# A new timetable for the side work of three engines inside the batches of an attention layer

### Which function is being tuned?

```python
x = L0_attn_hidden_states                       # (8, 512, 512) f32
x = x + layernorm(attention(layernorm(x)))      # 32 heads of 16, softmax over 512 keys, 4 projections with biases
x = x + layernorm(ffn(layernorm(x)))            # 512 -> 1536 -> 512
# ffn:
wq   = w.astype(float8_e4m3fn).astype(f32)      # for gate, up and down weights
gate = silu((x @ gate_wq) * gate_scale); up = (x @ up_wq) * up_scale
out  = ((gate * up) @ down_wq) * down_scale
```

### What was edited?

It sets other steps for the x transposes, the normalisation of x on ScalarE, the statistics of y on VectorE, and the five stages of a weight job. The last two stages of a batch's fifth job now fall into the first steps of the next batch (`job_at` takes step numbers of 32 and more). The second half of the magic number (max, then multiply) is done by GpSimd ahead of its add. GpSimd's last sum of a job (`weight_round`) stands at the start of a step in place of its end. On GpSimd the normalisation of a context, the moments of y and one reciprocal move by one step, the second residual sum from step 28 to 26, and the sending of its rows from step 30 to 27 (not in the last batch).

```diff
-    XT_AT = (11, 12, 14, 16)
-    Y_STATS_AT = (8, 18, 19, 20)
+    XT_AT = (12, 14, 15, 16)
+    X_NORM_AT = (7, 9, 13, 14)
+    Y_STATS_AT = (8, 16, 18, 19)
...
     MAGIC_AT, SUM_AT, BIG_AT, ROUND_AT, STORE_AT = (
-        (0, 6, 10, 22, 26), (1, 7, 11, 23, 29), (2, 8, 12, 24, 30), (5, 9, 13, 25, 31), (6, 10, 14, 26, 31))
+        (0, 6, 10, 14, 26), (1, 7, 12, 15, 30), (4, 8, 13, 17, 31), (5, 9, 14, 18, 32), (6, 10, 15, 20, 33))
...
     def job_at(steps, b, n):
 
-        j = b * len(steps) + steps.index(n) if n in steps else len(jobs)
+        back, at = (1, n + STEPS) if n + STEPS in steps else (0, n)
+        j = (b - back) * len(steps) + steps.index(at) if at in steps and b >= back else len(jobs)
         return j if j < len(jobs) else None
...
-                if n == 30 and b:
+                if n == (30 if last else 27) and b:
                     send_rows(b, 2)
                     send_rows(b, 3)
...
         def weight_sum(j):
+            pool.wait_ge(power, j + 1)
+            pool.tensor_scalar(w_magic, w_magic, 2.0 ** -6, 1.5 * 2.0 ** 20, ALU.max, ALU.mult).then_inc(magic, 1)
             pool.wait_ge(magic, j + 1)
...
         def turn(b, last):
             for n in range(STEPS):
                 before = side_end(b, n - 1)
+                j = job_at(ROUND_AT, b, n)
+                if j is not None:
+                    weight_round(j)
                 if before and before[0][0] in "qk":
                     parts(before[1], before[0])
...
-                if n == 16:
+                if n == 17:
                     normalise(b * O, 0, side_at[("o", T - 1), b] + 1 if b else None)
-                if n == 21 and b:
+                if n == 20 and b:
                     moments("out", b - 1)
                     inverse_std("out", b - 1)
-                if n == 20:
+                if n == 21:
                     times_reciprocal(b * O + 1, 1)
-                if n == 21:
+                if n == 22:
                     normalise(b * O + 1, 1, None)
...
-                if n == (27 if last else 28) and b:
+                if n == (27 if last else 26) and b:
                     add_residual(b, 2)
                     add_residual(b, 3)
...
-                j = job_at(ROUND_AT, b, n)
-                if j is not None:
-                    weight_round(j)
...
-                    if j == 3 and inverted >= 0:
-                        invert_back(inverted)
+                    if j == 3 and turned >= 0:
+                        invert_back(turned)
...
-                if 7 <= n < 7 + T and not last:
-                    normalise("in", x_rows, xn_ready, b + 1, n - 7)
+                if n in X_NORM_AT and not last:
+                    normalise("in", x_rows, xn_ready, b + 1, X_NORM_AT.index(n))
...
-                    dve.wait_ge(power, j + 1)
-                    dve.tensor_scalar(w_magic, w_magic, 2.0 ** -6, 1.5 * 2.0 ** 20, ALU.max, ALU.mult).then_inc(magic, 1)
```

More of the change, by code:

```diff
@@ L885, in turn @@
                 inverted = {2: b * O - 1, 12 if last else 10: b * O, 20: b * O + 1, 28 if last else 26: b * O + 2}.get(n, -1)
-                refined = {3: b * O - 1, 13 if last else 11: b * O, 21: b * O + 1, 29 if last else 27: b * O + 2}.get(n, -1)
+                turned = {2: b * O - 1, 12 if last else 10: b * O, 21: b * O + 1, 28 if last else 26: b * O + 2}.get(n, -1)
+                refined = {3: b * O - 1, 13 if last else 11: b * O, 22: b * O + 1, 29 if last else 27: b * O + 2}.get(n, -1)
                 act.wait_ge(pv_done, PV0 + b * STEPS + n - 1)
```

### Where does the old version spend its time?

One profiled execution on the slowest core, in us unless ns is written; L12 is line 12 of the kernel. 1 busy time (PEld: TensorE's weight loads), 2 busy tenths in 40 slices (PEclk: granted clock), 3 DMA queues, 4 the chain that ended last, 5 costly groups with the idle time before them and its releaser, 6 DMA issues.

```text
span 1561.6 us, 23442 instructions
## 1 busy us (share of the span) xinstructions
PE 1481.1 (95%) x8304; PEld 570.0 (37%) x8304; DVE 1047.9 (67%) x1853; ACT 922.3 (59%) x1678; POOL 736.0 (47%) x747
## 2 busy tenths in 40 slices
PE   5999999999999999999999999799999999999996
PEld 2222222222222222222223222255555555555553
DVE  5888888788788788788788878632534525345243
ACT  4587878787787787787877877722222232222221
POOL 3263746665574664763854842543323323233232
PEclk9999999999999999999999999999999999999998
DMA  6232233333332332323232233512010210102010
GB/s 168 70 78 78 62 90 77 103 83 80 101 84 79 104 79 79 104 75 85 80 98 65 76 86 99 153 48 95 27 55 28 81 55 27 55 27 79 31 54 27
DMA packets 95532, 118.00 MB, mean 76 GB/s; under 512 B 23988, under 2 KB 54708, under 8 KB 95412
## 3 DMA queue, kind: packets, MB, share of 16 engines
q1 hardware_dynamic: 95416, 116.51, 26.1%
HBM read 52.45 MB, written 21.50 MB: 47 GB/s over the span
## 4 chain that ended last, share of the span: by engine, by line
PE 69%; POOL 12%; issue 6%; SPq 4%; DVE 4%; ACT 3%; DMA 2%; POOLq 0%; DVEq 0%; ACTq 0%
PE ring L1581 21%; PE side L1152 13%; PE down_sums L1595 11%; PE contexts L1236 9%; PE scores L1220 7%; PE maxima_scores L1197 4%; POOL qkT L706 2%; DVE maxima L998 2%; POOL y L698 2%; POOL denominators L664 1%; SPq L483 1%; POOL ctxT_high L674 1%; POOL qkT L704 1%; POOL ctx_raw L676 1%; POOL denominators L672 1%
## 5 line engine op out<-in xcount | busy, mean ns | idle before, releaser
L998 DVE TENSOR_REDUCE maxima<-maxima_scores 128x1 f32<-128x512 f32 x1024 | 654.0, 681 | 118.1 <-PE maxima_scores L1197 112.8
L890 ACT ACTIVATE probs<-scores 128x512 f32<-128x512 f32 x1024 | 553.7, 602 | 155.7 <-PE scores L1220 152.5
L1220 PE MATMUL scores<-q_stack,k_stack 64*128 64x512 f16 x1024 | 316.4, 382 | 33.0 <-ACT probs L890 23.4
L1197 PE MATMUL maxima_scores<-k_stack,q_stack 64*128 64x512 f16 x1024 | 319.5, 382 | 9.3 <-DVE maxima L998 6.0
L1431 POOL TENSOR_TENSOR fuse_low<-fuse,fuse_high 128x512 fp32r<-128x512 f32 x96 | 137.7, 1434 | 358.5 <-ACT fuse_high L1459 358.5
L1236 PE MATMUL contexts<-probs,v_around_ones 128*32 128x512 f32 x2048 | 273.6, 606 | 5.3 <-ACT ctx_raw L831 1.8
L1521 DVE SCALAR_TENSOR_TENSOR fuse<-ring,up_scale,gate 128x512 f32<-128x512 f32 x96 | 72.1, 751 | 302.3 <-PE ring L1581 287.5
L1459 ACT CAST fuse_high<-fuse 128x512 fp32r<-128x512 f32 x96 | 59.4, 619 | 259.0 <-PE down_sums L1595 235.2
L1220 PEld LDWEIGHTS scores<-q_stack,k_stack 64*128 64x128 f16 x1024 | 62.8, 94 | 354.6 <-ACT probs L890 256.1
L1595 PE MATMUL down_sums<-down_q,fuse_high 128*128 128x512 f32 x380 | 164.7, 434 | 0.0
L1595 PE MATMUL down_sums<-down_q,fuse_low 128*128 128x512 f32 x380 | 148.9, 392 | 0.0
(11 more groups left out here) (229 smaller groups left out, 2215.4 us busy)
## 6 DMA issues: line engine op xcount, KB each, us to landing
q_stack<-qkT SPq DMA_DIRECT2D x192, 64.0 KB, 2.0
k_stack<-qkT SPq DMA_DIRECT2D x192, 64.0 KB, 2.0
x_rows<-in_L_attn_hidden_states SPq DMA_DIRECT2D x8, 1024.0 KB, 5.5
x_residual<-in_L_attn_hidden_states SPq DMA_DIRECT2D x32, 256.0 KB, 3.1
middle_rows<-y SPq DMA_DIRECT2D x32, 256.0 KB, 3.3
x_rows_ffn<-middle_rows SPq DMA_DIRECT2D x8, 1024.0 KB, 5.6
x_residual_ffn<-middle_rows SPq DMA_DIRECT2D x8, 1024.0 KB, 7.9
out_rows<-y_ffn SPq DMA_DIRECT2D x32, 256.0 KB, 2.2
```

The source lines that it names most:

```text
L890: act.activation(probs[:, n % 2, j, :], work[(b * (GH * STEPS) + GH * n + j) % RING][:], ACT.Exp, scale=float(D) ** -0.5).then_inc(p_full, 1)
L998: dve.tensor_reduce(maxima[:, g % 2, at:at + 1], bank[:], AX.X, ALU.max).then_inc(rot_free, 1)
L1197: mm = pe.matmul(bank[:], q_st[half, s, qc * P:qc * P + P], k_st[half, s, :], start=True, stop=True)
L1220: mm = pe.matmul(work[i % RING][:], k_st[half, s, c * P:c * P + P], q_st[half, s, :], start=True, stop=True)
```

### How long did it take before?

| | before |
|---|---|
| time, median of 3 (lowest to highest) | 1567.02 us (1564.76 to 1567.43) |
| profiled execution, time / span | 1563.45 us / 1561.6 us |
| busy: PE, DVE, ACT, POOL | 1481.1, 1047.9, 922.3, 736.0 us |
| busy from 550 to 620 us: PE, DVE, ACT, POOL | 68.31, 59.48, 55.50, 38.30 us of 70.00 |
| busy from 690 to 760 us: PE, DVE, ACT, POOL | 68.21, 59.15, 56.65, 36.95 us of 70.00 |
| granted TensorE clock from 60 to 970 us | 1.00 of 2.4 GHz |

### What was expected?

The prediction took TensorE as the bound in the attention part, with about 30 us of waits to win. Its terms, -5 - 3.5 - 1.5 + 2.5 = -7.5 us, led from 1567.0 to 1559.5 us, range 1550 to 1567.

### Faster or slower?

Change in run time: +1.4%.

| | before | after |
|---|---|---|
| time, median (lowest to highest) | 1567.09 us (1564.76 to 1567.43, 4 runs) | 1588.1 us (1587.8 to 1591.29, 4 runs) |
| ratio to before | | 1.0142, 95% interval 1.0124 to 1.0159 |
| profiled execution, time / span | 1563.45 / 1561.6 us | 1591.29 / 1589.3 us |
| busy: PE, DVE, ACT, POOL | 1481.1, 1047.9, 922.3, 736.0 us | 1495.2, 1022.6, 923.2, 803.7 us |
| mean granted TensorE clock | 0.992 | 0.979 |

A forecast was written before the change was run, and what follows sets the result against it.

The forecast's parts named there:

- That sum moves two steps earlier, into idle time. I take 3.5 of the 5.3 us.: GpSimd's residual sum, ahead of the last splitting of k, moves earlier; TensorE's 5.3 us maxima-row waits shrink by 3.5 us.
- The strongest way to the other side: Same-step dependences hold VectorE about 1 us in 14 places, maxima banks run out: 1573 us; slower by over 0.2%: 0.14.
- ScalarE's overflow test: The test comes one to three steps after GpSimd's sum; of 11.8 us of ScalarE waits, 5 us are won back.
- -5 - 1.5 + 2.5: In us: overflow-test waits -5; VectorE losing 36 operations -1.5; VectorE's mask waiting for GpSimd's same-step sum +2.5.
- GpSimd's new operation: GpSimd gains 36 operations moved from VectorE, about 1040 ns each, 37 us, mostly into idle time.

### Why was the prediction wrong?

**Outcome.** The forecast was 1559.5 us, faster by 7.5 us. The kernel took 1588.1 us and is slower by 21 us. The sign was wrong.

**The step that failed: "That sum moves two steps earlier, into idle time. I take 3.5 of the 5.3 us."** The prediction saw GpSimd idle at step 26 and put the 2.5 us of the second residual sum there. It did not ask when the operands of the sum are there. SyncE issues their loads in its step 25, behind eight DMAs of some 0.6 us each and the maxima rows; in one batch they were issued at 527.35 us, 7.5 us after GpSimd had become free. GpSimd waited 63.9 us for them in six batches, where it hadn't waited at all before. Everything behind the sum in its list waited along: the reciprocal product, for which ScalarE waited 27.0 us with the exponentials behind it, and the splitting of q and k.

**The main cause, shown.** With the loads issued first in that step and nothing else changed, the kernel took 1551.8 us in place of 1588.1. So the late load cost 35 to 36 us, more than the whole loss; without it the change would have won 13 us. With the sum and the sending of its rows back at their old steps it took 1566.9 us. On the kernel before, the moved sum cost 8.6 us with its load late (1573.6 us) and won some 20 us with its load first (1546.1 us). The path: TensorE waited 24.8 us for the exponentials with the load late and 7.5 us with it first. With the product put ahead of the sum, the load still late, ScalarE's wait was gone (0.4 us), but the time fell only to 1580.5 us: the delay then reached TensorE by the splitting of q and k and the maxima rows, for which it waited 37.9 us.

**A price that was left out: the clock.** The prediction counted waits alone. A wait of 3.5 us in TensorE was followed by 4 us at a granted clock of 0.59. Of the 27.7 us between the two profiled spans 13.6 us are idle time of TensorE and 14.1 us are busy time that the same matmuls took more. Summed from 60 to 1060 us, (1 - granted clock) came to 24.6 us against 1.7 us before. That sum isn't a price by itself: with the residual sum back at its old step it was still 10.5 us, and there the kernel took only about 2 us more than before, with TensorE busy for 1481.6 us.

**The strongest way to the other side** was named as VectorE held by same-step dependences on GpSimd's last rounding sum, 1573 us. That did not occur: no wait of VectorE for that sum stands in the rows, and TensorE's waits for VectorE's maxima fell from 8.7 to 2.1 us.

**ScalarE's overflow test: the mechanism was right, but what it won was lost elsewhere.** The prediction took 5 us back for ScalarE's waits ahead of its overflow test, and these 11.8 us are gone after. With the residual sum back at its old step TensorE waited 6.8 us for the exponentials in place of 23.4, but 28.9 us for the maxima rows in place of 5.3. So the rest of the new timetable stood about 2 us above before, where the prediction's terms for it make -4 us (-5 - 1.5 + 2.5). A term for the maxima rows that the other moves make late was missing. Which move won the 16.6 us was not tried apart.

**GpSimd's new operation was mis-sized.** It was priced at 1040 ns by a neighbour's row, 37 us in all; it took 1942 ns, 69.9 us. With it back on VectorE alone the changed kernel took 1585.9 us, so it carried some 2 to 3 us of the 21, not clear of the noise. The Trainium skill ("GPSIMD Engine Reference", section "3.1 Elementwise — side-by-side cycle accounting") gives about 2.6 cycles an element for a sum of two tensors. By the 1.2 GHz of the same page, 512 elements would be an estimated 1.1 us; the trace has 1.27 us for such a sum, and 1.94 us for this operation with two constants.

**The gain of moving the sum was too small, too.** It was put at 3.5 us. In the old timetable with the load in time the kernel gained 20 us: TensorE's waits for the maxima rows fell from 5.3 to 1.0 us, those for the exponentials from 23.4 to 13.6 us. The load's own move is part of that; the two were not tried apart. So the mechanism of this term was right, and what made it a loss was the late load.

**What stays open.** The rest of the new timetable costs 6 to 8 us even with the load first (1551.8 us against 1546.1 us). In the trace with the load first TensorE waits 19.1 us for the maxima rows, against 1.0 us with the old timetable. The trace points at the first steps of a batch, where GpSimd now does its last sum of a weight job (2.3 us) ahead of splitting k, and SyncE's filling of the stacks and the maxima rows follow: in one batch the splitting ended 3.2 us later than with the old timetable, and the maxima rows were issued 3.3 us later; 0.8 us of that is a shift of the whole stretch. That is argued from the order of the rows; no run moved this sum alone.

### What carries over to other kernels?

An idle stretch of an engine is a free place for an operation only if the operands are there by then. Follow them back to the DMA issue, and count what stands ahead of that issue in its queue at what an issue takes (here 0.6 us). An in-order engine that waits for a load holds back whatever short product another engine needs next; so a load goes ahead in its queue when its user moves ahead. When one way of a delay to the bound engine is cut, look for a second one behind it. And a wait of some microseconds in TensorE is to be priced with the low clock behind it: here the matmuls' busy time rose about as much as TensorE's idle time.

### What was not expected of the hardware?

- The same max-and-multiply by two constants on 128x512 f32 took 674 ns on VectorE and 1942 ns on GpSimd (36 times), where a sum of two tensors took GpSimd 1.27 us and a subtraction of a tile from itself 1.04 us.
- Issues on SyncE's queue: 8 DMAs of 32 KB took 4.95 us to issue, about half of the 10.37 us that GpSimd waited in that batch.
